# Pairwise bilinear products: plain float32 matmuls on two halves of the PE rows in place of split fp32r matmuls

### What is the reference?

```python
FIELD_NUM = 24
...
i_idx, j_idx = _pair_idx(x.shape[1])       # itertools.combinations
xi = x[:, i_idx, :]
xj = x[:, j_idx, :]
return jnp.einsum('bpe,pef->bpf', xi, W) * xj
```

### What does the change do?

W and x stay plain float32 and are not split. Fields are taken in couples (even i, odd i + 1): one transpose of 128 columns of x puts the even field on rows 0 to 63 and the odd one on rows 64 to 127 of `xt_sb`. W is laid out by the host in the same way, the matrices of even i on rows 0 to 63, those of odd i on rows 64 to 127, with zeros where a row half has no matrix. A product is one plain float32 matmul of 64 rows per PSUM bank, and matmuls of an even and an odd field alternate. `xt_sb` has two buffers, each tile has two groups of transposes in place of six, W goes straight into its own tile, stores are cut in seven chunks, and SyncE issues the first loads of x.

```diff
-    FIELDS = F - 1
+    COUPLES = F // 2
...
+    W_COL = [k * (F - k) for k in range(COUPLES + 1)]
...
+    products, steps, couple_of_step = [], [], []
+    for k in range(COUPLES):
+        even, odd = pieces(2 * k), pieces(2 * k + 1) if 2 * k + 1 < F - 1 else []
+        for c in range(len(even)):
+            step = [even[c]] + odd[c:c + 1]
+            steps.append(list(range(len(products), len(products) + len(step))))
+            couple_of_step.append(k)
+            products += step
...
+    GROUPS = [(0, 6), (6, COUPLES)]
+    AHEAD_BEFORE = [4, 8]
+    OWN_BEFORE = [0, 2]
...
+    CHUNKS = [(0, 2), (2, 4), (4, 6), (6, 8), (8, 10), (10, 14), (14, F - 1)]
...
-        w_split = sb("w_split", [P, PAIRS * E], fp32r)
+        w_sb = sb("w_sb", [P, W_COL[COUPLES] * E])
         x_sb = [sb(f"x_sb{n}", [P, F * E]) for n in range(X_BUFFERS)]
-        x_split = sb("x_split", [P, FIELDS, 3, E], fp32r)
-        xt_sb = sb("xt_sb", [P, FIELDS, 2, P], fp32r)
+        xt_sb = [sb(f"xt_sb{n}", [P, COUPLES, P]) for n in range(2)]
...
+            load_x0(0)
+            load_w(0)
+            load_x0(1)
+            load_w(1)
+            load_w(2)
+            load_w(3)
+            load_x(1)
+            load_w(4)
+            load_w(5)
+            load_x(2)
...
+            def transposes(s, g, slot):
+                k0, k1 = GROUPS[g]
+                for k in range(k0, k1):
+                    at = (k - k0) * P
+                    done = nc.tensor.transpose(slots[slot][:, at:at + P],
+                                               x_sb[s % X_BUFFERS][:, 2 * k * E:2 * (k + 1) * E], identity[:])
                 done.then_inc(transposes_ready, 1)
...
+            def banks(n):
+
                 i, j0, jn = products[n]
-                for v in range(2):
-                    for a in range(0, jn, BANK_PAIRS):
-                        b = min(a + BANK_PAIRS, jn)
-                        q = FIRST_PAIR[i] + j0
-                        done = nc.tensor.matmul(slots[slot][:, a * E:b * E], xt_sb[:, i, v, :],
-                                                w_split[:, (q + a) * E:(q + b) * E], start=(v == 0), stop=(v == 1))
-                done.then_inc(product_ready, 1)
+                first = min(jn, BANK_PAIRS) if jn <= BANK_PAIRS else jn // 2
+                start = 0 if jn <= BANK_PAIRS else BANK_PAIRS - first
+                return [(start, j0, first)] + ([(BANK_PAIRS, j0 + first, jn - first)] if jn > first else [])
+
+            def multiply(s, n, slot, part):
+                i = products[n][0]
+                at, j, jn = banks(n)[part]
+                rows = slice(i % 2 * E, i % 2 * E + E)
+                col = W_COL[i // 2] + j
+                return nc.tensor.matmul(slots[slot][:, at * E:(at + jn) * E], xt_sb[s % 2][rows, i // 2, :],
+                                        w_sb[rows, col * E:(col + jn) * E], start=True, stop=True)
...
+                        for part in range(2):
+                            for m, (slot, before) in zip(steps[n], taken):
+                                if part == 0:
+                                    free(tile, before)
+                                if part < len(banks(m)):
+                                    done = multiply(s, m, slot, part)
+                                    if part == len(banks(m)) - 1:
+                                        done.then_inc(product_ready[products[m][0] % 2], 1)
```

More of the change, by code:

```diff
@@ L8 @@
 SLOTS = 4
+X_BUFFERS = 4
 def pairwise_bilinear(nc, x, w, out):
     fp32 = mybir.dt.float32
-    fp32r = mybir.dt.float32r
     ALU = mybir.AluOpType
@@ L23, in pairwise_bilinear, with pieces @@
     TILES = B // P
-    X_BUFFERS = 4
-    FIELDS = F - 1
+    COUPLES = F // 2
     PAIRS = F * (F - 1) // 2
     FIRST_PAIR = [i * (2 * F - i - 1) // 2 for i in range(F)]
+    W_COL = [k * (F - k) for k in range(COUPLES + 1)]
     BANK_PAIRS = BANK // E
     SLOT_PAIRS = SLOT_BANKS * BANK_PAIRS
[L31 to L37, removed]
+    def pieces(i):
         partners = F - 1 - i
@@ L40, in pairwise_bilinear @@
         cut = [partners * c // n for c in range(n + 1)]
-        products += [(i, a, b - a) for a, b in zip(cut, cut[1:])]
-    PRODUCTS = len(products)
[L46 to L52, removed]
+        return [(i, a, b - a) for a, b in zip(cut, cut[1:])]
@@ new lines, in pairwise_bilinear, with halves_done @@
+    products, steps, couple_of_step = [], [], []
[6 more added lines that the diff above has]
+            products += step
+    PRODUCTS = len(products)
+    def halves_done(n):
+        return sum(p[0] % 2 == products[n][0] % 2 for p in products[:n + 1])
@@ L54, in uses_of @@
+    HALF_PRODUCTS = [sum(p[0] % 2 == h for p in products) for h in range(2)]
+    GROUPS = [(0, 6), (6, COUPLES)]
+    AHEAD_BEFORE = [4, 8]
+    OWN_BEFORE = [0, 2]
     def uses_of(first, last):
         uses = []
-        for i in range(FIELDS):
+        for k in range(COUPLES):
             if first:
-                uses += [("own", g) for g in range(len(GROUPS)) if OWN_BEFORE[g] == i]
-            uses += [("product", n) for n, piece in enumerate(products) if piece[0] == i]
+                uses += [("own", g) for g in range(len(GROUPS)) if OWN_BEFORE[g] == k]
@@ L61, in uses_of, with holds @@
             if not last:
-                uses += [("ahead", g) for g in range(len(GROUPS)) if AHEAD_AFTER[g] == i]
-        return uses
-    assert len(uses_of(False, False)) % SLOTS == 0
+                uses += [("ahead", g) for g in range(len(GROUPS)) if AHEAD_BEFORE[g] == k]
+            uses += [("step", s) for s in range(len(steps)) if couple_of_step[s] == k]
+        return uses
+    def holds(use):
+        kind, n = use
+        return [("product", m) for m in steps[n]] if kind == "step" else [use]
@@ L69, in plan @@
     def plan(first, last):
         uses = uses_of(first, last)
[L72 to L75, removed]
+        steady = [h for use in uses_of(False, False) for h in holds(use)]
+        at = -sum(len(holds(use)) for use in uses) if first else 0
+        holder = {} if first else {u % SLOTS: (*h, -1) for u, h in enumerate(steady)}
         planned = []
[L77 to L80, removed]
@@ L81, in plan @@
-        return planned
[L84 to L90, removed]
+        for use in uses:
+            taken = []
+            for h in holds(use):
+                slot = at % SLOTS
+                taken.append((slot, holder.get(slot)))
+                holder[slot] = (*h, 0)
+                at += 1
+            planned.append((*use, taken))
@@ L92, in pairwise_bilinear @@
+        return planned
+    assert sum(len(holds(use)) for use in uses_of(False, False)) % SLOTS == 0
+    assert TILES % X_BUFFERS == 0
+    CHUNKS = [(0, 2), (2, 4), (4, 6), (6, 8), (8, 10), (10, 14), (14, F - 1)]
+    chunk_first = [min(n for n, p in enumerate(products) if p[0] >= i0) for i0, _ in CHUNKS]
+    chunk_end = chunk_first[1:] + [PRODUCTS]
+    W_PARTS = [(0, 1), (1, 2), (2, 4), (4, 6), (6, 9), (9, COUPLES)]
+    X0_PARTS = [(2 * a, 2 * b) for a, b in GROUPS]
     x_tiles = x.rearrange("(t p) f e -> t p (f e)", p=P)
@@ L113, in pairwise_bilinear @@
         w_loaded = [sem(f"w_loaded{n}") for n in range(len(W_PARTS))]
-        w_high_ready = sem("w_high_ready")
-        w_high_vector = sem("w_high_vector")
-        w_ready = [sem(f"w_ready{n}") for n in range(len(W_PARTS))]
+        x0_loaded = [sem(f"x0_loaded{n}") for n in range(len(X0_PARTS))]
         x_loaded = [sem(f"x_loaded{n}") for n in range(X_BUFFERS)]
-        x_high_ready = sem("x_high_ready")
-        x_split_ready = sem("x_split_ready")
         transposes_ready = sem("transposes_ready")
         xt_ready = sem("xt_ready")
-        product_ready = sem("product_ready")
+        product_ready = [sem("even_ready"), sem("odd_ready")]
         scaled = sem("scaled")
@@ L153, in all_tiles, with load_w, load_x0, load_x @@
                 program(rounds, s, False, TILES - 1 - number(rounds, s))
-        assert TILES % X_BUFFERS == 0
         @block.sync
         def _(sp):
-            for n, (i0, i1) in enumerate(W_PARTS):
-                cols = pair_cols(i0, i1)
-                sp.dma_start(out_sb[0:E, cols], w_cols[:, cols]).then_inc(w_loaded[n], 16)
+            def load_w(n):
+                k0, k1 = W_PARTS[n]
+                cols = slice(W_COL[k0] * E, W_COL[k1] * E)
+                sp.dma_start(w_sb[:, cols], w_cols[:, cols]).then_inc(w_loaded[n], 16)
+            def load_x0(n):
+                cols = slice(X0_PARTS[n][0] * E, X0_PARTS[n][1] * E)
+                sp.dma_start(x_sb[0][:, cols], x_tiles[0, :, cols]).then_inc(x0_loaded[n], 16)
+            def load_x(tile):
+                sp.dma_start(x_sb[tile][:], x_tiles[tile]).then_inc(x_loaded[tile], 16)
+            load_x0(0)
[8 more added lines that the diff above has]
+            load_x(2)
             def store(c, s, first, left):
@@ L178, in load_x, with evacuate @@
```

(134 more changed lines are left out.)

25 lines of the change are left out of this document (5 added, 20 removed).

### What did one profiled run look like?

How to read it: one execution, slowest core, us unless ns; L and a number is a source line. 1 busy time by engine, 2 the same in 40 slices (tenths; PEclk the granted TensorE clock), 3 DMA queues, 4 the chain that set the end, 5 groups by cost and what they waited for, 6 DMA issues and landing times.

```text
span 810.4 us, 14250 instructions
## 1 busy us (share of the span) xinstructions
PE 763.9 (94%) x4736; PEld 666.7 (82%) x4736; DVE 684.6 (84%) x968; ACT 280.5 (35%) x231; POOL 135.3 (17%) x44
## 2 busy tenths in 40 slices
PE   4779999999999999999999999999999999999995
PEld 3668888888888888888888888888888888888883
DVE  6859888889888888988888988888988888898886
ACT  3543333432333442333443333343233344233320
POOL 5561111101111101111100111110111110111100
PEclk9999999999999999999999999999999999999998
DMA  9979999999999999999999999999999999998888
GB/s 210 295 294 406 409 405 408 409 415 413 408 407 408 405 404 421 408 408 406 407 402 420 413 403 411 403 409 411 415 407 406 409 403 406 420 409 372 365 367 366
DMA packets 42207, 319.32 MB, mean 394 GB/s; under 512 B 4752, under 2 KB 4752, under 8 KB 21456
## 3 DMA queue, kind: packets, MB, share of 16 engines
q1 hardware_dynamic: 37584, 293.95, 89.8%
q10 hardware_dynamic: 4608, 25.17, 8.2%
HBM read 29.69 MB, written 289.41 MB: 394 GB/s over the span
## 4 chain that ended last, share of the span: by engine, by line
PE 84%; ACT 8%; DVE 3%; POOL 2%; issue 1%; DMA 1%; ACTq 0%; DVEq 0%
PE slot L296 63%; PE slot L285 21%; ACT xt_sb L195 8%; POOL w_split L254 2%; DVE out_sb L365 1%; DVE w_split L339 1%; DMA out_sb<-w_dram 1%; DVE w_split L342 1%; POOL x_split L242 0%; ACT w_split L189 0%; ACTq L178 0%; DVEq L96 0%
## 5 line engine op out<-in xcount | busy, mean ns | idle before, releaser
L365 DVE TENSOR_TENSOR out_sb<-slot,x_sb 128x640 f32<-128x640 f32 (+9 forms) x960 | 666.1, 763 | 110.1 <-PE slot L296 108.2
L296 PE MATMUL slot<-w_split,xt_sb 128*128 128x512 f32 (+7 forms) x3264 | 635.4, 346 | 11.6 <-DVE out_sb L365 3.2
L296 PEld LDWEIGHTS slot<-w_split,xt_sb 128*128 128x128 f32 x3264 | 507.2, 191 | 90.3 <-DVE out_sb L365 15.8
L195 ACT CAST xt_sb<-slot 128x1024 fp32r<-128x1024 f32 x192 | 187.8, 979 | 494.7 <-PE slot L285 494.7
L285 PE MATMUL slot<-identity,x_split 128*128 128x128 f32 x1472 | 198.9, 278 | 26.6 <-ACT xt_sb L195 15.8
L242 POOL TENSOR_TENSOR x_split<-x_sb,x_split 128x1472 fp32r<-128x1472 f32 (+2 forms) x33 | 109.3, 3313 | 616.2 <-ACT x_split L182 616.2
L285 PEld LDWEIGHTS slot<-identity,x_split 128*128 128x128 f32 x1472 | 166.9, 142 | 45.0 <-ACT xt_sb L195 19.3
L182 ACT CAST x_split<-x_sb 128x2944 fp32r<-128x2944 f32 (+2 forms) x33 | 85.3, 2586 | 3.5 <-DMA x_sb<-x_dram 3.5
L254 POOL TENSOR_TENSOR w_split<-out_sb,w_split 64x2624 fp32r<-64x2624 f32 (+4 forms) x5 | 25.2, 5056 | 11.7 <-ACT w_split L189 11.6
L339 DVE CAST w_split<-out_sb 64x1472 fp32r<-64x1472 f32 (+3 forms) x4 | 10.6, 2643 | 7.8 <-DMA out_sb<-w_dram 7.8
L189 ACT CAST w_split<-out_sb 64x2624 fp32r<-64x2624 f32 (+4 forms) x5 | 9.7, 1956 | 2.3 <-DMA out_sb<-w_dram 2.3
## 6 DMA issues: line engine op xcount, KB each, us to landing
out_dram<-out_sb SPq DMA_DIRECT2D x32, 1440.0 KB, 5.4
out_dram<-out_sb SPq DMA_DIRECT2D x32, 1312.0 KB, 5.6
out_dram<-out_sb SPq DMA_DIRECT2D x32, 1184.0 KB, 5.8
out_dram<-out_sb SPq DMA_DIRECT2D x32, 1152.0 KB, 5.0
out_dram<-out_sb SPq DMA_DIRECT2D x32, 1056.0 KB, 6.1
out_dram<-out_sb SPq DMA_DIRECT2D x32, 960.0 KB, 6.1
out_dram<-out_sb SPq DMA_DIRECT2D x32, 928.0 KB, 6.4
out_dram<-out_sb SPq DMA_DIRECT2D x32, 800.0 KB, 6.7
```

What stands on the lines that cost most here:

```text
L195: nc.scalar.copy(xt_sb[:, i0:i1].rearrange("p i v b -> p (i v b)"), slots[slot][:, 0:(i1 - i0) * 2 * P]).then_inc(xt_ready, 1)
L296: done = nc.tensor.matmul(slots[slot][:, a * E:b * E], xt_sb[:, i, v, :], w_split[:, (q + a) * E:(q + b) * E], start=(v == 0), stop=(v == 1))
L365: nc.vector.tensor_tensor(out_sb[:, o:o + jn * E], slots[slot][:, 0:jn * E], x_tile[:, xj:xj + jn * E], ALU.mult).then_inc(scaled, 1)
```

### How fast was the old version?

| | |
|---|---|
| time, median of 3 runs | 811.48 us (811.27 to 812.07) |
| span of the profiled execution | 810.4 us |
| PE busy | 763.9 us, 94% |
| DVE busy | 684.6 us, 84% |
| ACT busy | 280.5 us, 35% |
| POOL busy | 135.3 us, 17% |
| DMA, queue 1 (W and stores) and queue 10 (x) | 89.8% and 8.2% of 16 engines' span |
| moved | 319.32 MB, mean 394 GB/s |

### Did it help?

Run time went down by 4.1%.

The kernel after takes 777.92 us (median of 4 runs, 776.98 to 781.54) against 811.78 us before: ratio 0.9591, 95% interval 0.9574 to 0.9609. The profiled execution after has a span of 778.5 us, before 810.4 us, so a sum over the two traces explains 31.9 us.

The account below looks back on a forecast made before the run. With TensorE at about 710 us and VectorE at 666 us, transfers were to bound the kernel: 319 MB at 409 to 415 GB/s or more, 769 to 781 us, plus 12 us lost; 784 us named, range 758 to 835.

Parts of the forecast that it names:

- TensorE was the limit, by a little: Steady part before: TensorE busy 195 of 200 us, VectorE 174; VectorE's 110 us idle before multiplies nearly all waits for products.
- Products on two halves of the rows cost what two fp32r terms cost, at most 660 us: TensorE's products: even and odd field side by side cost like two split terms, near 635 us, at most 4% more.
- the 52 estimated: TensorE's transposes: 46 to 12 per tile, so 199 us become about 52 us.
- about 710: TensorE's products and transposes together need about 710 us, so it stops being the limit.
- the two halves work at the same time: TensorE's products: even and odd fields' matmuls run side by side on two row halves, keeping products near 635 us.
- The factor of four: TensorE's products, in the slower case: a plain float32 matmul costs as much as four of fp32r, 173 ns each.
- the named way to slower: TensorE: halves do not run at once and float32 costs four fp32r matmuls, about 1,180 us; chance of slower 0.25.
- Then the transfers set the end: DMA after the change: bytes stay at 319 MB, which at 409 GB/s is 781 us, and this bounds the kernel.
- The sum: Whole kernel: 769 to 781 us of transfers plus 12 us lost; 784 us named, 3% less than before.
- 12 us lost: DMA at start and end: of some 28 us lost before in first three and last four slices, perhaps 12 stay.
- 16 had been counted on for both ends: DMA at start and tail: loss beside full-rate transfers falls from some 28 us to perhaps 12 us.
- a faster TensorE was to lift the tail: Last four slices, near 367 GB/s before: a faster TensorE raises their rate, part of cutting the loss to 12 us.

### Why was the prediction right?

**The cause, outright.** The change gains 33.9 us (811.78 to 777.92 us; 31.9 us between the two profiled executions) in two ways. First, no engine splits W any more, so the first tile is short: VectorE begins tile 1 at 35.1 instead of 60.2 us. Taking the split of W out of the old kernel, whose transposes had been halved before, made tile 1 begin 18.0 us earlier (at 43.8 for 61.8 us) and the kernel 12.0 us faster (803.69 to 791.73 us); the 8.7 us from there to 35.1 are not taken apart. Second, TensorE no longer holds the steady tiles, since 12 transposes replace 46 and products cost about the same: the mean tile falls from 24.06 to 23.57 us, 14.8 us over 30 tiles, and there the transfers stop it. Halving the transposes alone in the old kernel brought 8 us net (811.91 to 803.69 us). Against both, the stores that have backed up take 8.0 us longer at the end.

**TensorE was the limit, by a little: right.** With half of the transposes gone the old kernel's tiles shortened from 24.06 to 23.4 us, and its stores began to make VectorE wait (26.7 us in all). That the DMA queues were never empty before, at 409 GB/s, did not mean that they set the pace: after the change they ran at 416 GB/s or more in 25 of 40 slices of the span.

**Products on two halves of the rows cost what two fp32r terms cost, at most 660 us: the mechanism right, the bound passed.** They measured 682 us against 635, 7% more, the transposes 57 us for the 52 estimated, and TensorE was busy 730 us for about 710. With all products on one half of the rows the kernel took 2,018 us, with TensorE 99% busy: each record of a product took 586 ns in place of 193. About a factor of two of this is the overlap, since at the same pace the two halves start two records in the 0.53 us in which one half starts one; the rest is that on one half TensorE kept the slower pace throughout, which only the durations show (844 ns for a record of 384 columns, 501 ns with both halves).

That the two halves work at the same time was an assumption of the prediction. The trace shows it by a record each 193 ns where 346 columns at 0.85 ns take 295 ns. The factor of four in the named way to slower had no row either. The runs show two records per matmul of 0.85 ns per column each, 1.7 ns together, where an fp32r matmul of 128 columns took 27 ns longer than one of 64 (231 for 204 ns), 0.42 ns per column, and one of 512 columns 233 ns longer than one of 64 (437 for 204 ns), 0.52 ns per column: a factor of 3 to 4.

The named way to slower, two halves that take turns at four times the price of fp32r, was put at 1,180 us. It did not come. At the faster pace such a kernel would take some 1,020 us (3,264 records of 295 ns and 57 us of transposes, an estimate); the kernel with all products on one half took 2,018 us at the slower pace, 1.65 ns per column in place of 0.85.

**Then the transfers set the end: right.** With half of the output not stored, the new kernel took 742.2 us, 36 us less (one run), and its tiles 22.7 us. Its stores take 19 us to land where they took 5, since the output buffer lets them fall behind by up to a tile before VectorE must wait.

**The sum, 784 us for 777.9: the rate was mis-sized, and the lost time came out partly by luck.** The sum was 319 MB at 409 to 415 GB/s, 769 to 781 us, and 12 us lost where the queues are not full; so 781 to 793 us, of which 784 was named. The profiled execution of the new kernel moved 417 GB/s on the mean of its full slices, the third to the 39th, which makes 766 us, and lost 12 us. The rate was too low because 409 GB/s was what TensorE let through and not what the transfers can do: 9.83 MB per tile in 24.06 us is 409. The 12 us lie elsewhere than was said. By the same reckoning the old kernel lost 21 us in its first three slices and 8 us in its last four. With W used as loaded the new one lost under 3 us at the start, a gain of 18 us where 16 had been counted on for both ends. But a faster TensorE was to lift the tail as well, and there the loss grew to 9.5 us, because the buffered stores drain after the last product: from the start of tile 31 it is 36.3 us for 28.3.

### What carries over to other kernels?

Cut a span at the starts of its first and its last steady round: start, rounds and drain are three accounts, and a change can gain in two and lose in the third. When an engine that is just ahead of the transfers is made lighter, the steady part gains only down to the transfers' pace (23.6 us per tile here, for 22.7 with half of the stores), and what was buffered on the way is paid at the end (8.0 us here). One-time preparation of weights by the engines that also do the first tile's work can be worth more than the steady part (here 18.0 us of the start of tile 1, against 14.8 us over 30 tiles). A DMA share of 1.00 does not tell whether transfers are the limit, it was 1.00 in the middle before and after; a wait for a store does (27.5 us of VectorE's waits after). And a rate read from a kernel that something else holds back is no measure of what the transfers can do (409 GB/s before, 417 GB/s after).

### What had not been expected

- Products on one half of the rows did not cost twice but nearly three times the time of both halves. TensorE kept the slower pace for the whole run, 99% busy, and the granted clock read 1.00. An operation that the change leaves alone shows the pace: a transpose takes 420 to 429 ns at the slower, 275 to 282 ns at the faster. Why one half alone kept TensorE at the slower pace stays open.
- The old kernel's TensorE ran at that slower pace up to 31.5 us (420 ns for a transpose), the new one's only up to 13 us (282 ns from there on), so a part of the long first tile is its slow pace.
- The rate with the queue always full is not constant: 418 to 430 GB/s up to about 430 us, 403 to 423 after 520 us, for the same stores and loads. The cause is not shown.
- A second copy of W, 4.5 MB, cost the first tile about 10 us (tile 1 at 53.9 us against 43.8 us with one copy): loads issued in the first 7 us landed up to 40 us later, beside the first stores. TensorE waited for them, and its granted clock was 0.50 from 27 to 51 us, where a transpose took 414 ns for 282 ns after it, so a part of the 10 us is its pace.
